# Row 0 of a four-row attention and expert kernel: order of the first loads, masking of the position bias, place of the key turns and of the value projection

**Profile.** The page is one execution under the profiler, slowest core; times in us unless marked ns, Lnnn a source line. Parts: engine busy times, 40 slices in busy tenths (PEclk is TensorE's granted clock), DMA queues, the critical chain, the costliest instruction groups (busy, mean ns, idle before and its releaser), DMA issues.

```text
span 976.5 us, 12645 instructions
## 1 busy us (share of the span) xinstructions
PE 918.9 (94%) x4133; PEld 542.6 (56%) x4133; DVE 633.2 (65%) x1281; ACT 417.1 (43%) x789; POOL 107.0 (11%) x108
## 2 busy tenths in 40 slices
PE   7888899999999999999899998999999998999988
PEld 3747544545766545554876644554675744555445
DVE  4767788873844598883662588886473567888221
ACT  2110366674311356766221236667232134677420
POOL 6221000000321000000420100000032100000000
PEclk8999999999999999999999999999999998999999
DMA  8201597602200478712020268750220058770020
GB/s 278 57 1 22 81 118 88 107 3 87 87 0 1 83 109 116 85 48 84 8 86 1 49 96 117 88 87 3 87 87 0 1 98 115 93 87 3 2 87 21
DMA packets 43249, 65.21 MB, mean 67 GB/s; under 512 B 9735, under 2 KB 29101, under 8 KB 42925
## 3 DMA queue, kind: packets, MB, share of 16 engines
q1 hardware_dynamic: 41576, 63.81, 36.5%
q10 hardware_dynamic: 1412, 0.53, 0.2%
q0 software_dynamic: 192, 0.01, 0.0%
HBM read 25.99 MB, written 2.10 MB: 29 GB/s over the span
## 4 chain that ended last, share of the span: by engine, by line
PE 71%; DVE 10%; DMA 7%; issue 5%; ACT 4%; SPq 3%; DVEq 0%; ACTq 0%
PE PS L1081 32%; PE PS L1309 11%; PE PS L1269 10%; PE PS L1285 9%; DMA QS<-max_rows 4%; DVE neg_max L963 4%; PE PS L1381 3%; SPq L436 2%; ACT PROB L714 1%; DMA WO<-in_L_xattn_wo 1%; PE PS L1362 1%; DMA KS<-k_parts 1%; PE PS L1129 1%; PE PS L1370 1%; DVE y_den L884 1%
## 5 line engine op out<-in xcount | busy, mean ns | idle before, releaser
L963 DVE TENSOR_REDUCE neg_max<-PS 128x1 f32<-128x512 f32 x512 | 321.5, 680 | 55.2 <-PE PS L1269 51.7
L714 ACT ACTIVATE PROB<-PS 128x512 f32<-128x512 f32 x512 | 272.3, 601 | 117.4 <-PE PS L1285 116.3
L1269 PE MATMUL PS<-KS,QS 96*128 96x512 f32 x384 | 176.4, 476 | 8.3 <-DMA KS<-k_parts 4.7
L1285 PE MATMUL PS<-QS,KS 98*128 98x512 f32 x384 | 152.0, 402 | 0.8 <-ACT PROB L714 0.8
L1309 PE MATMUL PS<-PROB,V 128*17 128x512 f32 x1024 | 134.7, 601 | 10.1 <-DMA QS<-max_rows 10.1
L1269 PEld LDWEIGHTS PS<-KS,QS 96*128 96x128 f32 x384 | 72.3, 190 | 105.9 <-DVE neg_max L963 75.9
L519 POOL TENSOR_TENSOR rstd<-var_eps,minus_half 128x2 f32<-128x2 f32 (+1 forms) x40 | 32.1, 803 | 675.0 <-DVE var_eps L794 675.0
L1285 PEld LDWEIGHTS PS<-QS,KS 98*128 98x128 f32 x384 | 72.5, 191 | 18.1 <-ACT PROB L714 8.9
L609 ACT ACTIVATE geluT<-PS 128x512 f32<-128x512 f32 x32 | 19.1, 597 | 107.1 <-PE PS L1081 107.1
L1081 PE MATMUL PS<-actT,W 128*128 128x512 f32 x128 | 57.5, 608 | 1.1 <-ACT actT L646 1.1
L1081 PE MATMUL PS<-W,hT 128*128 128x256 f32 x256 | 56.0, 379 | 0.9 <-DVE hT L906 0.9
(11 more groups left out here) (166 smaller groups left out, 1205.3 us busy)
## 6 DMA issues: line engine op xcount, KB each, us to landing
W<-in_L_xattn_w SPq DMA_DIRECT2D x8, 1024.0 KB, 7.5
QS<-q_parts SPq DMA_DIRECT2D x64, 128.0 KB, 4.7
KS<-k_parts SPq DMA_DIRECT2D x64, 128.0 KB, 4.9
QS<-q_parts SPq DMA_DIRECT2D x64, 64.0 KB, 2.3
KS<-k_parts SPq DMA_DIRECT2D x64, 64.0 KB, 2.3
QS_lent<-q_parts SPq DMA_DIRECT2D x32, 128.0 KB, 4.4
KS_lent<-k_parts SPq DMA_DIRECT2D x32, 128.0 KB, 4.7
x_in<-in_x SPq DMA_DIRECT2D x4, 512.0 KB, 3.6
```

What stands on the lines that cost most here:

```text
L714: act.activation(PROB[:, blk % 2, s % NJ, half, :], PS[:, SCORE_BANK + u % SCORE_BANKS, :], ACT.Exp, scale=KD ** -0.5).then_inc(exped.sem, 1)
L963: nc.vector.tensor_reduce(neg_max[:, g % 2, c:c + 1], PS[:, n % MAX_BANKS, :], AX.X, ALU.max, negate=True).then_inc(max_red.sem, 1)
L1269: pe.matmul(PS[:, n % MAX_BANKS, :], QS[slot][0:ROW_MAX, j, t * P:(t + 1) * P], KS[slot][0:ROW_MAX, j, :], start=True, stop=True).then_inc ...
L1285: pe.matmul(PS[:, SCORE_BANK + u % SCORE_BANKS, :], KS[slot][0:ROWS, j, st * P:(st + 1) * P], QS[slot][0:ROWS, j, :], start=True, stop=Tru ...
```

**Starting point.**

- median of 3 runs: 977.66 us (974.63 to 985.2)
- the profiled execution's own time: 978.2 us
- its span, first to last instruction: 976.5 us
- TensorE busy: 918.9 us (94%)
- VectorE busy: 633.2 us (65%)
- ScalarE busy: 417.1 us (43%)
- GpSimd busy: 107.0 us (11%)
- data moved by DMA: 65.21 MB

**Reference program.**

```python
# first layer, per batch row; emb = layernorm(x) + ctx
q = emb @ wq + bq
k = emb @ wk + bk
v = emb @ wv + bv
mask = abs(idx[:, None] - idx[None, :]) < 64
w = pos_bias * mask                      # [512, 512], the same for all rows
ek = exp(k - max(k, axis=1))
ew = exp(w - max(w, axis=1))
num = einsum('tj,bjd->btd', ew, ek * v)
den = einsum('tj,bjd->btd', ew, ek)
y = sigmoid(q) * num / den
attn = y @ wo + bo
a = layer_norm(attn + emb, gamma, beta)
first = layer_norm(relu(a @ w1 + b1) @ w2 + b2 + a, gamma, beta)
x = x + tanh(g_xattn) * first
# second layer: layernorm, two 16-head attentions mixed by a router,
# layernorm, two of eight experts chosen per row, gated residual
```

**Change tried.** The work of row 0 and of the setup is reordered. `WK` is sent before `POS`, and each weight has a semaphore of its own. Of `POS` only the columns that a tile's band can reach are loaded (192, 256, 256 and 192 of 512), the rest is cleared by VectorE, and the masking and the maxima run over those columns only. The product for the first half of K goes before the turn of the small vectors. The turns of `ek` of row 0 go into banks 6 and 7, before the turns of `EWN`. V of row 0 is projected after the denominator's products, and `EKV` of row 0 is made after the first reciprocal. The places of `EK_far` and `EKV_far` are exchanged, and the sums of far tiles are two functions. The numbers of spins change: 5, 1 and 1 for the start, the keys and y.

```diff
--- before.py
+++ after.py
@@ -65,8 +65,12 @@
 EARLY_QK = 6
 ROUTE_STEP = 5
 ROUTE_BANK = 5
+NEAR = tuple((max(0, n * P - BAND), min(T, (n + 1) * P + BAND)) for n in range(NT))
+FAR = tuple((n, lo, hi) for n in range(NT) for lo, hi in ((0, NEAR[n][0]), (NEAR[n][1], T)) if hi > lo)
+POS_BANKS = (4, 5, 0, 1)
+FIRST_EK_BANK = 6
 SPIN_BANK, LAST_SPIN_BANK = 6, 5
-SPINS = {"start": 4, "y": 3, "ln1": 3, "ff": 2, "ln2": 2, "sums": 2, "weights": 6}
+SPINS = {"start": 5, "keys": 1, "y": 1, "ln1": 3, "ff": 2, "ln2": 2, "sums": 2, "weights": 6}
 QK_BANKS = (2, 3, 4, 5, 6, 7, 3, 4)
 
 
@@ -189,8 +193,8 @@
         ekT = at("ekT", ra + 8192, [P, ND, T])
         EK = at("EK", ra + 12288, [P, NT, D])
         EKV = at("EKV", ra + 16384, [P, NT, D])
-        EK_far = at("EK_far", ra, [P, len(STRIPS), D])
-        EKV_far = at("EKV_far", ra + 8192, [P, len(STRIPS), D])
+        EK_far = at("EK_far", ra + 8192, [P, len(STRIPS), D])
+        EKV_far = at("EKV_far", ra, [P, len(STRIPS), D])
         den = at("den", ra + 20480, [P, ND, T])
         x_in = at("x_in", ra + 24576, [P, NT, D])
         z_in = at("z_in", ra + 28672, [P, NT, D])
@@ -241,13 +245,14 @@
 
         rows_loaded = sem("rows_loaded")
         vectors_loaded = [sem("vectors_loaded0"), sem("vectors_loaded1")]
-        xattn_loaded = sem("xattn_loaded")
+        wk_loaded, wq_loaded, wv_loaded, wo_loaded = (sem(f"{w}_loaded") for w in ("wk", "wq", "wv", "wo"))
         pos_loaded = sem("pos_loaded")
         mha_loaded = sem("mha_loaded")
         gates_loaded = sem("gates_loaded")
         consts_made = sem("consts_made")
         ident_made = sem("ident_made")
         exponent_made = sem("exponent_made")
+        far_cleared = sem("far_cleared")
         pos_masked = sem("pos_masked")
         pos_max_made = sem("pos_max_made")
         pos_exp_made = sem("pos_exp_made")
@@ -466,9 +471,16 @@
 
             load_x(0)
             load_context(0)
-            sp.dma_start(POS[:, :, :], pos_bias.rearrange("(n p) j -> p n j", p=P)).then_inc(pos_loaded, 16)
-            for dst, src in ((WK, wk), (WQ, wq), (WV, wv), (WO, wo)):
-                sp.dma_start(dst[:, :, :], src.rearrange("(k p) n -> p k n", p=P)).then_inc(xattn_loaded, 16)
+            def load_weight(dst, src, done):
+                sp.dma_start(dst[:, :, :], src.rearrange("(k p) n -> p k n", p=P)).then_inc(done, 16)
+
+            load_weight(WK, wk, wk_loaded)
+            sp.wait_ge(far_cleared, len(FAR))
+            for n, (lo, hi) in enumerate(NEAR):
+                sp.dma_start(POS[:, n, lo:hi], pos_bias[n * P:(n + 1) * P, lo:hi]).then_inc(pos_loaded, 16)
+            load_weight(WQ, wq, wq_loaded)
+            load_weight(WV, wv, wv_loaded)
+            load_weight(WO, wo, wo_loaded)
             for dst, src in ((bo_row, row(bo)), (gamma_row, row(gamma)), (beta_row, row(beta)),
                              (beta_b2_row, row(b2)), (RB, row(mha_rb)), (FRB, row(ffn_rb))):
                 sp.dma_start(dst[:, :], src.broadcast_to([P, src.shape[1]])).then_inc(rows_loaded, 16)
@@ -526,12 +538,14 @@
             def wide(v):
                 return v[:, :].rearrange("p (a d) -> p a d", a=1).broadcast_to([P, NT, D])
 
-            def far_sums(b):
-
-                pool.wait_ge(v_done.sem, v_done.at(b, 2))
+            def ek_far_sums(b):
+
                 pool.wait_ge(ek_copied.sem, ek_copied.at(b, 2))
                 for f, (_, _, _, (i, j)) in enumerate(STRIPS):
                     nc.gpsimd.tensor_tensor(EK_far[:, f, :], EK[:, i, :], EK[:, j, :], ALU.add).then_inc(ek_far_made.sem, 1)
+
+            def ekv_far_sums(b):
+
                 pool.wait_ge(ekv_made.sem, ekv_made.at(b, 2))
                 for f, (_, _, _, (i, j)) in enumerate(STRIPS):
                     nc.gpsimd.tensor_tensor(EKV_far[:, f, :], EKV[:, i, :], EKV[:, j, :], ALU.add).then_inc(ekv_far_made.sem, 1)
@@ -563,21 +577,21 @@
                     roots(after, 0)
                 roots(b, 4)
                 if after is not None:
-                    far_sums(after)
+                    ek_far_sums(after)
+                    ekv_far_sums(after)
                     residuals(after, b)
 
             pool.wait_ge(exponent_made, 1)
             roots(0, 0)
 
-            pool.wait_ge(pos_loaded, 16)
-            for n in range(NT):
-                nc.gpsimd.affine_select(out=POS[:, n, :], in_=POS[:, n, :], compare_op=ALU.is_ge, fill=0.0,
-                                        base=BAND - 1 - n * P, pattern=[[1, T]],
+            pool.wait_ge(pos_loaded, NT * 16)
+            for n, (lo, hi) in enumerate(NEAR):
+                mid = n * P + BAND
+                nc.gpsimd.affine_select(out=POS[:, n, lo:mid], in_=POS[:, n, lo:mid], compare_op=ALU.is_ge, fill=0.0,
+                                        base=BAND - 1 - n * P + lo, pattern=[[1, mid - lo]],
                                         channel_multiplier=-1).then_inc(pos_masked, 1)
-            pool.wait_ge(pos_masked, NT)
-            for n in range(NT):
-                nc.gpsimd.affine_select(out=POS[:, n, :], in_=POS[:, n, :], compare_op=ALU.is_ge, fill=0.0,
-                                        base=BAND - 1 + n * P, pattern=[[-1, T]],
+                nc.gpsimd.affine_select(out=POS[:, n, mid:hi], in_=POS[:, n, mid:hi], compare_op=ALU.is_ge, fill=0.0,
+                                        base=BAND - 1 + n * P - mid, pattern=[[-1, hi - mid]],
                                         channel_multiplier=1).then_inc(pos_masked, 1)
             pool.wait_ge(rows_loaded, 16 * 8)
             nc.gpsimd.tensor_tensor(beta_b2_row[:, :], beta_b2_row[:, :], beta_row[:, :], ALU.add).then_inc(rows_made, 1)
@@ -586,8 +600,9 @@
             nc.gpsimd.tensor_scalar(gated_beta_row[:, :], beta_row[:, :], gates[:, 0:1], None, ALU.mult).then_inc(rows_made, 1)
             pool.wait_ge(rows_made, 3)
             pool.wait_ge(x_loaded.sem, x_loaded.at(0, 16))
+            ek_far_sums(0)
             residuals(0, None)
-            far_sums(0)
+            ekv_far_sums(0)
             batch_row(0, 1)
             with pool.Fori(1, B - 1) as b:
                 batch_row(b, b + 1)
@@ -630,10 +645,10 @@
                     act.activation(q_exp[:, i, :], PS[:, 2 + i, :], ACT.Exp, bias=neg_bq[:, i:i + 1],
                                    scale=-1.0).then_inc(q_exp_made.sem, 1)
 
-            def copy_ek(b):
+            def copy_ek(b, bank=2):
                 for i in range(2):
                     act.wait_ge(ek_turned.sem, ek_turned.at(b, i + 1))
-                    act.activation(EK[:, 2 * i:2 * i + 2, :].rearrange("p a d -> p (a d)"), PS[:, 2 + i, :],
+                    act.activation(EK[:, 2 * i:2 * i + 2, :].rearrange("p a d -> p (a d)"), PS[:, bank + i, :],
                                    ACT.Copy).then_inc(ek_copied.sem, 1)
 
             def batch_row(b, before, after):
@@ -722,12 +737,12 @@
             copy_emb(0)
             act.wait_ge(gates_loaded, 32)
             nc.scalar.activation(gates[:, :], gates[:, :], ACT.Tanh).then_inc(gates_made, 1)
-            act.wait_ge(pos_max_made, 1)
+            act.wait_ge(pos_max_made, 3)
             for n in range(NT):
                 nc.scalar.activation(EWN[:, n, :], POS[:, n, :], ACT.Exp, bias=pos_max[:, n:n + 1]).then_inc(pos_exp_made, 1)
             act.wait_ge(vectors_copied, 2)
             exp_kq(0)
-            copy_ek(0)
+            copy_ek(0, FIRST_EK_BANK)
             batch_row(0, None, 1)
             with act.Fori(1, B - 1) as b:
                 batch_row(b, b - 1, b + 1)
@@ -882,6 +897,8 @@
                     dve.wait_ge(q_exp_made.sem, q_exp_made.at(b, i + 1))
                     linked(nc.vector.scalar_tensor_tensor(y_den[:, i, :], q_exp[:, i, :], 1.0, den[:, i, :], ALU.add, ALU.mult))
                     nc.vector.reciprocal(y_den[:, i, :], y_den[:, i, :])
+                    if i == 0 and before is None:
+                        make_ekv(b)
                 for i in range(ND):
                     dve.wait_ge(num_done.sem, num_done.at(b, i + 1))
                     linked(nc.vector.scalar_tensor_tensor(yT[:, i, :], den[:, i, :], col("bv", i), PS[:, 2 + i, :], ALU.mult, ALU.add))
@@ -1042,25 +1059,33 @@
                     make_ekv(after)
                 assert links[0] == DVE_LINKS, links[0]
 
+            for n, lo, hi in FAR:
+                nc.vector.memset(POS[:, n, lo:hi], 0.0).then_inc(far_cleared, 1)
+            zero_slot(0)
             for h in range(2):
                 x_moments(0, h)
             for h in range(2):
                 make_emb(0, h)
+            zero_slot(1)
+            dve.wait_ge(pos_masked, 2 * NT)
+            for tiles in (slice(0, 1), slice(1, 3), slice(3, 4)):
+                n, (lo, hi) = tiles.stop - tiles.start, NEAR[tiles.start]
+                if n == 1:
+                    band = POS[:, tiles, lo:hi]
+                else:
```

(37 more changed lines are left out.)

**Effect.** New time over old: 0.9953, so close to no change.

The changed kernel takes 978.55 us (median of 21 runs, 972.66 to 987.68). The kernel before takes 982.82 us over its 21 runs (974.63 to 990.91), of which the three told above were the first. The ratio is 0.9953, with a 95% interval of 0.9935 to 0.9971, so the gain is 4.6 us, between 2.9 and 6.4 us. Ratios leave out executions that took over 1.5% more than the shortest of their kernel. The profiled execution of the changed kernel took 979.25 us, with a span of 977.5 us.

The account below looks back on a forecast made before the run. One chain through row 0's front was taken to set its end: the denominator starts 9.2 us earlier, 7.2 us remain at y after V's move, so 977.7 - 7.2 = 970.5 us, 8 times in 10 between 965.5 and 975.5.

Parts of the forecast that it names:

- The main cause of the gain: Row 0's front: with WK first, K waits only for embT, at 11.1 us instead of 15.06; 4 us from the wait.
- The clock: Row 0's K and Q: granted clock 0.58 from 15 to 20 us becomes full, worth about 2 us.
- The place of V: Row 0: V's 3.7 us only move behind the denominator, mostly hidden by the first reciprocal; 7.2 of 9.2 us remain.
- the forecast of the front: Row 0: denominator starts near 23.4 us and ends near 28.8, V near 32.5, EKV near 33.2, numerator near 39.
- the small vectors' turns: Between the halves of K in row 0: they take some 1.3 us off the gain.
- the four half projections: K and Q of row 0: four of 1.7 us at the full clock, Q ending near 19.4 us instead of 24.25.
- 977.7 - 7.2 = 970.5: Whole kernel: the time before, 977.7 us, less the 7.2 us remaining at y gives 970.5 us.
- The range of 10 us: Whole kernel: total between 965.5 and 975.5 us, 8 times in 10.
- the gain should reach the end: Behind y: the rest of row 0 is tied to y and later rows keep their order, so 7.2 us persist.
- the forecast of y: End of row 0's front: y near 40.2 us, against 47.4 before.

Follow-up runs that it names:

- the kernel before with a warm front: The kernel before with four more spins (products of ones) in TensorE's gaps ahead of K; median 979.4 us, 0.9971 of the kernel before.
- the repeated run: The changed kernel once more, unaltered; 976.6 us, 0.9943 of the kernel before.

**Why the prediction was wrong.**

**The main cause of the gain, foreseen.** Row 0's front was bare, and TensorE stood in it for the last of four weights. With the key weight first, K starts at 11.23 us instead of 15.06, and the first product behind the mixer's result (the one with `WO`) at 40.59 us instead of 47.43: 6.84 us, where 7.2 were forecast. When the changed kernel was made to wait for all four weights again, that product started at 44.80 us; with the whole bias loaded and masked again it started at 45.18 us. So the lead needs both. Whichever of the two is undone, more than 4 us of the 6.84 are gone, as its own path then sets the start.

**The clock, foreseen.** About 2 us were put down to the clock. In the kernel before TensorE waited 2.17 us for the small vectors, the clock fell to 0.50 (1.2 GHz) at 12.4 us, a second wait of 1.21 us followed, and the clock came back at 19.2 us. With nothing but four products of ones added there (one at the start, three in these two waits), the clock was 1.00 from 12 to 20 us, K's eight products took 3.70 us instead of 5.76 and 5.64, and the product with `WO` came 2.05 us sooner than in a run in which K started only 0.12 us later. The Trainium skill, TensorE: Matmul & The Clock Gate, section "Part 1: The HAM clock gate", says that "the default state is throttled, and activity releases the throttle". The traces agree in so far as both of the kernel before, with its waits, have the half clock (0.55 and 0.50 from 12 to 16 us), and both of the changed kernel, without them, have 1.00. They do not show a throttled start: the granted clock of the kernel before is 1.00 from 0 to 12 us.

**The place of V, foreseen.** It was said that V is only moved and that the denominator's 9.2 us shrink to 7.2 at y. The denominator came 9.45 us sooner, y 6.84. With V put back in front of the denominator the product with `WO` started at 41.14 us, 0.55 us later: V's 3.6 us run beside a reciprocal of 3.35 us, but push EKV, the second reciprocal and the numerator back. Up to the numerator's end, 39.0 us, the forecast of the front was right to 0.4 us. Two misses cancel in that: the small vectors' turns took 0.74 us and not 1.3, and the four half projections some 1.8 us each and not 1.7. The 0.4 us missing at y are VectorE's last two operations on it, 1.5 us where 1.2 were left for them. From the end of Q to the denominator it was 8.35 us and is 3.88; 3.72 of the difference are V, and the other 0.7 come from turning `ek` earlier, which no run undoes alone.

**The first step that failed: "977.7 - 7.2 = 970.5".** The base was mis-sized. The 977.66 us were the median of three runs that spread over 10.6 us. Over 21 runs the same kernel has a median of 982.82 us. Of the 8.05 us between forecast (970.5) and result (978.55), 5.16 are this base (982.82 - 977.66). The range of 10 us was as wide as the three runs' own spread and left nothing for the gain's error.

**The second step that failed, in part: "the gain should reach the end".** The remaining 2.9 us are 7.2 less the 4.3 between the medians. Of them 0.4 are the forecast of y. The other 2.5 are a rough figure, as the gain's interval reaches from 2.9 to 6.4 us. Over all executions whose clock was recorded and that the ratios use, the kernel before had a mean of 982.5 us at a mean granted clock of 0.9861 (65 executions), the changed one 977.2 us at 0.9887 (30 executions). That is 5.3 us, with a standard error of 0.6, worked out from the two means' own scatter. So of the 6.2 to 6.8 us of the front, 0.9 to 1.5 us did not arrive. That is 1.5 to 2.5 standard errors, and a loss of this size is likely but not certain.

The traces show where the lead can go: row 0's own attention. From its first maximum to that of row 1 the two traces of the kernel before take 230.0 and 228.5 us, the two of the changed kernel 231.5 each. TensorE's wait there for the row maxima, which a DMA brings, was 1.24 and 1.09 us in the kernel before, and the clock stayed at 1.00. In the changed kernel it was 2.62 and 2.57 us, and 3.4 us at half clock came with it, a loss of 1.7 us. The four other kernels with a shortened front have it as well, with waits of 2.32 to 2.43 us, low clock behind each, and 231.2 to 233.0 us to the next row. From the issue of the copy to TensorE's restart it is 4.3 and 4.1 us in the kernel before and 5.3 to 5.6 in the six others. One of these six is the kernel before with nothing but four products of ones added, so the longer wait does not need the changed code.

Over the whole span, time not given to the clock is (1 - 0.9861) x 981 = 13.6 us before and (1 - 0.9887) x 975 = 11.0 us after, a difference of 2.6 us. Before, 3.4 us of it fell in the front (6.8 us at half clock), of which only about 2 cost time, since TensorE was waiting anyway for the rest. So the changed kernel is given some 0.8 us less clock behind its front than the kernel before, with a standard error of 0.6, which is not clear of zero.

**What stays open.** Why the copy of the row maxima takes longer when the front is shorter isn't shown, and that it always does isn't either. Both traces of the kernel before are of executions that took 978.2 and 978.3 us, 4 us less than its mean, and may hold shorter waits than its usual ones. The sums of the wait over all rows are less clear: 10.1 and 8.2 us in the kernel before, 12.5 and 12.9 in the changed one, 10.6, 12.0 and 10.6 in the changed one with the weights' wait, V or the whole bias put back, and 8.2 in the kernel before with a warm front. Two parts of the change are in the code of the later rows too (the places of `EK_far` and `EKV_far`, and far sums that no longer wait for V), and no run undoes them alone. And since the kernel before measured 1.0037 of itself when it was run as a kernel of its own, 4.6 us can't be told from 6 us by these runs. What is settled is the direction and the front's 6.2 to 6.8 us; the best estimate is that about 5 us of them reach the end.

**What to carry to other kernels.**

When a bare front waits for several loads on one semaphore, give each its own and send first what the first product needs; then look at once for the next path, since here the order of the weights was worth about 2 us of 6.8 while the whole bias was still masked, and the rest came only with the narrower one. Fill TensorE's pauses ahead of a dense stretch: four idle products gave 2 us in the front. Follow a lead in the trace to the next wait for a DMA, as row 0's attention gave part of it back. Take the base of a forecast from many runs, or forecast a ratio: the median of three was off by 5.2 us, and the change was worth 4.6.

**What the runs showed of the hardware that was not expected.**

The clock fell in the middle of a dense kernel, behind single waits of 2.5 us: at 132.3 us after a wait of 2.62, at 130.7 in the repeated run after 2.57. It did not fall behind waits of 1.24 and 1.09 us at the same place in the kernel before. The length of the wait doesn't settle it, though: in the kernel before a wait of 2.46 us ended at 597.55 us with no low clock near it, and in its second trace the clock fell at 595.3 us in a wait of 1.83. The low stretches of the changed kernel keep their place in the row: 132.3, 364.4 and 596.5 us in the first trace, 130.7, 362.8 and 595.0 us in the second.

Loads in flight together did not land in the order of issue. In the kernel before, the bias (1 MB) was issued at 1.86 us and took 10.2 us, the key weight (256 KB) was issued behind it at 2.41 us and took 9.1, so that it landed first, at 11.5 us. In the changed kernel the key weight took 5.7 us.
